# Picking the third tile inside attention, with all chunk steps in preparation and the picking rounds

### What does this kernel compute?

```python
sim = einsum('bnhd,pkhd->pbnhk', q, pk_keys)
scores, idx = top_k(sim, 16)
index = (idx[0][..., :, None] + (idx[1] * 64)[..., None, :])      # 256 candidates
score = (scores[0][..., :, None] + scores[1][..., None, :])
final_scores, pk_idx = top_k(score, 16)
ind = take_along_axis(index, pk_idx) + head_offset
w = softmax(final_scores)
k = einsum('bnhk,bnhkd->bnhd', w, keys_table[ind])
v = einsum('bnhk,bnhkd->bnhd', w, values_table[ind])
attn = softmax(where(causal, einsum('bihd,bjhd->bhij', q * 64**-0.5, k), -max))
h = h + einsum('bhij,bjhd->bihd', attn, v) @ Wo
# fourth layer: the gradient of a small network's loss over h, one AdamW step, then retrieval
# fifth layer: a mixture of 8 experts
```

### What was edited?

VectorE's `pick_rows` becomes a generator that yields at 18 places. Rounds 0 and 1 run it through; for tile 2 attention advances it by one piece after the first head's maximum and two pieces in each head, and the gradient runs its last piece. ScalarE copies each tile's similarities from PSUM into SBUF, and the picks read them there. The stage after attention is gone; the similarities of tile 2 are computed ahead of attention, and the takes of tile 0 go into the fills with those of tiles 1 and 2.

```diff
-FILL_TURN = ((0, 1), (0, 1))
-FILL_GRADIENT = ((3, 1), (1, 1), (0, 1), (3, 1), (1, 0), (1, 0))
-FILL_PREPARE = ((1, 1), (1, 0), (1, 1), (1, 0), (2, 1), (1, 1), (1, 0), (1, 1), (2, 1))
-FILL_PICKS = (((19, 5), (4, 1)), ((18, 5), (4, 1)))
-FILL_LAST = (45, 12)
+FILL_TURN = ((0, 3), (0, 2))
+FILL_GRADIENT = ((0, 2), (0, 2), (0, 1), (0, 1), (0, 2))
+FILL_PREPARE = ((1, 1), (1, 1), (1, 1), (1, 1), (2, 1), (1, 1), (2, 1), (1, 1), (2, 1))
+FILL_PICKS = (((22, 6), (4, 1)), ((23, 6), (4, 1)))
+FILL_LAST = (53, 14)
...
 (TensorE)
             def fill(b, steps, groups):
                 for i in range(max(steps, groups)):
                     if i < groups:
-                        take_group(b, 1 + at_group[0] // GROUPS, at_group[0] % GROUPS)
-                        at_group[0] = (at_group[0] + 1) % (2 * GROUPS)
+                        take_group(b, at_group[0] // GROUPS, at_group[0] % GROUPS)
+                        at_group[0] = (at_group[0] + 1) % (NT * GROUPS)
                     if i < steps:
                         dense_steps(b, 1)
...
-            def gradient(b, turned_picks, fills=()):
+            def gradient(b, following):
...
-                between()
+                if following:
+                    turn_ranks(b + 1)
+                    fill(b + 1, *FILL_TURN[0])
                 pe.wait_ge(s["ml_n"], b + 1)
-                picks_taken(turned_picks)
                 turned(sims[:, 1], s["nTm_mm"])
-                between()
+                if following:
+                    pair_scores(b + 1)
+                    fill(b + 1, *FILL_TURN[1])
...
                     for f in FILL_PICKS[t]:
                         fill(b, *f)
                     turn_picks(b + 1, t)
-                attention(b, b * NT + (NT + 2))
                 similarities(b + 1, 2)
-                take_first(b + 1)
-                fill(b + 1, *FILL_TURN[0])
+                attention(b, b * NT + (NT + 2), True)
                 turn_picks(b + 1, 2)
-                dense_inputs(b + 1)
-                gradient(b, b * NT + 2 * NT, FILL_GRADIENT)
+                gradient(b, True)
...
 (ScalarE)
+            def keep_similarities(b, t):
+                act.wait_ge(s["sim_mm"], b * NT + t + 1)
+                nc.scalar.copy(rest.rearrange("p g k -> p (g k)"), sims[0:P].rearrange("p c k -> p (c k)")).then_inc(s["sim_kept"], 1)
...
                 for t in range(2):
+                    keep_similarities(b + 1, t)
                     fill(b, *FILL_PICKS[t][0])
                     soften(b + 1, t)
                     fill(b, *FILL_PICKS[t][1])
                     turn_weights(b + 1, t)
-                attention(b)
-                keep(b + 1)
-                soften(b + 1, 2)
-                take_first(b + 1)
-                fill(b + 1, *FILL_TURN[0])
+                keep_similarities(b + 1, 2)
+                attention(b, (b + 1, 2))
                 turn_weights(b + 1, 2)
-                dense_inputs(b + 1)
-                gradient(b, FILL_GRADIENT)
+                log_sums(b + 1)
+                gradient(b, True)
...
 (VectorE)
             def spread_weights(b, t):
                 dve.wait_ge(s["wT_done"], b * NT + t + 1)
+                if not (isinstance(b, int) and b == 0):
+                    dve.wait_ge(s["freed"], b * (NT * GROUPS) + ((t + 1 - NT) * GROUPS + RING))
...
-            def attention(b):
+            def attention(b, picking=iter(())):
...
                 softmax_max(0)
+                next(picking, None)
                 for h in range(H):
...
                     last.then_inc(s["s_norm"], 1)
                     if h + 1 < H:
                         softmax_max(h + 1)
+                    next(picking, None)
+                    next(picking, None)
...
                 for t in range(2):
-                    pick_rows(b + 1, t)
-                attention(b)
-                for t in range(2):
+                    for _ in pick_rows(b + 1, t):
+                        pass
                     spread_weights(b + 1, t)
-                pick_rows(b + 1, 2)
-                spread_weights(b + 1, 2)
-                dense_inputs(b + 1)
-                gradient(b)
+                picking = pick_rows(b + 1, 2)
+                attention(b, picking)
+                gradient(b, picking)
```

More of the change, by code:

```diff
@@ L57 @@
 FAR = 1024.0
-FILL_TURN = ((0, 1), (0, 1))
-FILL_GRADIENT = ((3, 1), (1, 1), (0, 1), (3, 1), (1, 0), (1, 0))
-FILL_PREPARE = ((1, 1), (1, 0), (1, 1), (1, 0), (2, 1), (1, 1), (1, 0), (1, 1), (2, 1))
-FILL_PICKS = (((19, 5), (4, 1)), ((18, 5), (4, 1)))
-FILL_LAST = (45, 12)
-assert all(sum(f[k] for f in FILL_TURN + FILL_GRADIENT + FILL_PREPARE + FILL_PICKS[0] + FILL_PICKS[1]) == (STEPS + 1, 2 * GROUPS)[k] for k in range(2))
+FILL_TURN = ((0, 3), (0, 2))
[3 more added lines that the diff above has]
+FILL_LAST = (53, 14)
+FILLS = FILL_TURN + FILL_GRADIENT + FILL_PREPARE + sum(FILL_PICKS, ())
+assert sum(f[0] for f in FILLS) == STEPS + 1 and sum(f[1] for f in FILLS) == NT * GROUPS
 HID, E = 256, 8
@@ L242, in tower @@
         dense = bank("dense", 2)
-        places = sims[0:P, 0, 0:H * K].bitcast(U32).rearrange("p (h k) -> p h k", k=K)
-        codes = sims[0:P, 0, 128:128 + 2 * HD * K].bitcast(U32).rearrange("p (h a r) -> p h a r", h=HD, a=2)
+        place_banks = (sims[0:P, 0], sims[0:P, 0], dense[0:P, 1])
         names = """loaded_first loaded fold_mm fold_done prep tapd x_in tok_mm tok_act tok_sq conv h0_done ln_stats
             ln_var ln_std ln_inv ln_n nT_mm nT_done ml_stats ml_var ml_std ml_inv ml_n nTm_mm nTm_done qk_mm
-            v_done rope_a rope_b rope_done ret_mm ret_done mix_mm h1_done sim_mm sim_read fdiff fexp fsum
+            v_done rope_a rope_b rope_done ret_mm ret_done mix_mm h1_done sim_mm sim_kept sim_read fdiff fexp fsum
             frec wgt_done tw_mm wT_done next_ready idx_taken wbd_done kept freed kv_done vo_mm vo_done q_mm
@@ L473, in dense_step, with turn_ranks @@
                         last.then_inc(s["acc_mm"], 1)
-            def dense_inputs(b):
+            def turn_ranks(b):
                 for h in range(HD):
@@ L480, in dense_inputs, with pair_scores @@
                 last.then_inc(s["rank_mm"], 1)
-                fill(b, *FILL_TURN[1])
+            def pair_scores(b):
                 pe.wait_ge(s["rank_done"], b + 1)
@@ L567, in similarities @@
                 else:
-                    pe.wait_ge(s["sim_read"], b * NT + t)
+                    pe.wait_ge(s["sim_kept"], b * NT + t)
                 for c in range(2):
@@ L603, in take_group @@
                 last.then_inc(s["freed"], 1)
-            def take_first(b):
-                for g in range(GROUPS):
-                    take_group(b, 0, g)
             at_group = [0]
@@ L614, in fill, with attention @@
                     if i < groups:
-                        take_group(b, 1 + at_group[0] // GROUPS, at_group[0] % GROUPS)
-                        at_group[0] = (at_group[0] + 1) % (2 * GROUPS)
+                        take_group(b, at_group[0] // GROUPS, at_group[0] % GROUPS)
+                        at_group[0] = (at_group[0] + 1) % (NT * GROUPS)
                     if i < steps:
                         dense_steps(b, 1)
-            def attention(b, turned_picks):
+            def attention(b, turned_picks, following):
                 pe.wait_ge(s["kv_done"], b * (2 * NT) + 2 * NT + 1)
@@ L650, in attention @@
                 queries(0)
+                if following:
+                    pe.wait_ge(s["sim_kept"], b * NT + 2 * NT)
                 scores(0)
@@ L665, in attention @@
                 mix(H - 1).then_inc(s["o_mm"], 1)
-            def gradient(b, turned_picks, fills=()):
-                fills = iter(fills)
+            def gradient(b, following):
+                fills = iter(FILL_GRADIENT if following else ())
                 def between():
                     fill(b + 1, *next(fills, (0, 0)))
-                between()
+                if following:
+                    turn_ranks(b + 1)
+                    fill(b + 1, *FILL_TURN[0])
                 pe.wait_ge(s["ml_n"], b + 1)
-                picks_taken(turned_picks)
                 turned(sims[:, 1], s["nTm_mm"])
-                between()
+                if following:
+                    pair_scores(b + 1)
+                    fill(b + 1, *FILL_TURN[1])
                 pe.wait_ge(s["nTm_done"], b + 1)
@@ L705, in gradient @@
                 last.then_inc(s["g_mm"], 1)
+                between()
             def retrieve(p, chosen):
@@ L764, in _ @@
             prepare(0)
-            for t in range(2):
+            for t in range(NT):
                 similarities(0, t)
                 turn_picks(0, t)
-            similarities(0, 2)
-            take_first(0)
+            turn_ranks(0)
             fill(0, *FILL_TURN[0])
-            turn_picks(0, 2)
-            dense_inputs(0)
+            pair_scores(0)
+            fill(0, *FILL_TURN[1])
             for f in FILL_GRADIENT:
@@ L791, in _ @@
```

(97 more changed lines are left out.)

### Where does the old version spend its time?

One profiled execution on the slowest core, in us unless ns is written; L12 is line 12 of the kernel. 1 busy time (PEld: TensorE's weight loads), 2 busy tenths in 40 slices (PEclk: granted clock), 3 DMA queues, 4 the chain that ended last, 5 costly groups with the idle time before them and its releaser, 6 DMA issues.

```text
span 6938.0 us, 89815 instructions
## 1 busy us (share of the span) xinstructions
PE 5992.2 (86%) x25104; PEld 4187.5 (60%) x25104; DVE 3254.5 (47%) x14110; ACT 2045.9 (29%) x4406; POOL 4305.2 (62%) x4574
## 2 busy tenths in 40 slices
PE   3698998989898898989889898989889888997867
PEld 2566665665666566566656656666666666665533
DVE  6354452536445253645535364543526354450156
ACT  0132322323232332323233232323223232322322
POOL 2776757667575757757575775757576675757200
PEclk9875766768575676757576675857667685766667
DMA  1211212112121212212121221212121121212000
GB/s 39 78 52 45 55 40 55 45 49 53 43 53 39 55 42 53 53 42 53 40 55 40 55 53 42 53 40 56 40 55 48 47 53 42 53 40 54 16 20 13
DMA packets 165436, 321.94 MB, mean 46 GB/s; under 512 B 82140, under 2 KB 88884, under 8 KB 164718
## 3 DMA queue, kind: packets, MB, share of 16 engines
q0 software_dynamic: 144384, 295.20, 16.2%
q1 hardware_dynamic: 20158, 19.80, 1.0%
q10 hardware_dynamic: 304, 0.07, 0.0%
HBM read 310.17 MB, written 4.61 MB: 45 GB/s over the span
## 4 chain that ended last, share of the span: by engine, by line
PE 58%; DVE 23%; issue 8%; POOL 5%; ACT 4%; DMA 1%; DVEq 0%; ACTq 0%; POOLq 0%; SPq 0%
PE gath L601 9%; PE accu L470 7%; PE dense L460 6%; POOL store L420 5%; PE sims L640 5%; PE accu L646 5%; PE work L529 3%; PE work L633 3%; PE work L628 2%; DVE picks L1203 2%; DVE idxf L1207 2%; DVE picks L1212 2%; DVE ranks L1216 2%; PE dense L461 2%; PE dense L455 2%
## 5 line engine op out<-in xcount | busy, mean ns | idle before, releaser
L420 POOL DMA_INDIRECT store<-in,idx_now x4512 | 4288.5, 950 | 2039.0 <-issue 1361.1
L601 PEld LDWEIGHTS gath<-wbd,store 128*128 128x128 f32 (+1 forms) x9024 | 1653.3, 283 | 367.3 <-issue 248.4
L601 PE MATMUL gath<-wbd,store 128*128 128x8 f32 (+1 forms) x9024 | 1644.9, 322 | 175.2 <-DMA store<-in,idx_now 94.7
L470 PE MATMUL accu<-dense_w,store 128*128 128x375 f32 x2048 | 960.3, 555 | 1.8
L843 ACT ACTIVATE past<-dense,edge 128x375 bf16<-128x375 f32 x1024 | 589.3, 575 | 1033.8 <-PE dense L455 1030.6
L460 PE MATMUL dense<-parts_f,hot 128*128 128x375 bf16 x3072 | 779.8, 369 | 63.9 <-ACT dense_w L851 60.6
L460 PEld LDWEIGHTS dense<-parts_f,hot 128*128 128x128 bf16 x3072 | 286.9, 105 | 490.8 <-issue 411.7
L851 ACT ACTIVATE dense_w<-dense 128x375 f32<-128x375 f32 x1024 | 496.0, 484 | 281.9 <-PE dense L461 268.2
L470 PEld LDWEIGHTS accu<-dense_w,store 128*128 128x128 f32 x2048 | 426.8, 223 | 98.4 <-issue 50.8
L646 PEld LDWEIGHTS accu<-shared 125*125 125x125 f32 x1536 | 332.0, 328 | 152.8 <-issue 150.3
L455 PE MATMUL dense<-ranksT,hot 128*128 128x375 bf16 x1008 | 366.8, 364 | 58.2 <-ACT past L843 58.2
(11 more groups left out here) (268 smaller groups left out, 6631.7 us busy)
## 6 DMA issues: line engine op xcount, KB each, us to landing
store<-in,idx_now POOLq DMA_INDIRECT x4512
x_in<-in SPq DMA_DIRECT2D x16, 187.5 KB, 3.4
store<-in SPq DMA_DIRECT2D x1, 2048.0 KB, 8.3
queries_kept<-n3T SPq DMA_DIRECT2D x16, 93.8 KB
h_saved<-h SPq DMA_DIRECT2D x16, 93.8 KB
store<-queries_kept SPq DMA_DIRECT2D x16, 93.8 KB, 2.3
store<-h_saved SPq DMA_DIRECT2D x16, 93.8 KB
out<-store SPq DMA_DIRECT2D x16, 93.8 KB
```

Of the source, the lines that this page charges most:

```text
L420: nc.gpsimd.indirect_dma_start(rows[0:slots, r * PER + i, :], None, kv_table, bass.IndirectOffsetOnAxis(ap=idx_now[0:slots, at:at + 1], ax ...
L470: last = mm(accu[:, 0, 0:S], table[:, h, c, :], dense_w[:, (i - 1) % 2, :], start=(c == 0), stop=(c == CHUNKS - 1))
L601: last = mm(gath[:, 0, at:at + 8], rows[0:slots, r * PER + i, :], wbd[0:slots, t * GATHERS + n, :], start=True, stop=True)
```

### How long did it take before?

| | |
|---|---|
| time, median of 3 runs | 6,940.37 us (6,934.91 to 6,947.83) |
| profiled execution: its own time | 6,939.84 us |
| its span | 6,938.0 us |
| TensorE matmuls busy | 5,992.2 us, 86% |
| GpSimd busy | 4,305.2 us, 62% |
| VectorE busy | 3,254.5 us, 47% |
| ScalarE busy | 2,045.9 us, 29% |
| chain that ended last | TensorE 58%, VectorE 23%, issue 8%, GpSimd 5% |
| granted TensorE clock, mean | 0.689 of full speed |

### What did the forecast say?

TensorE and GpSimd's gathers were taken as the bounds: 263 us to the 35th group, 28 of steps, then 8, 3, 3, 3, 100 and 4.5 make about 412 us an iteration; 240 plus some 30 more gives 7,200 us, range 7,030 to 7,320.

### What happened to the run time?

Slower: a run takes 1.4% more time than it did.

The changed kernel takes 7,037.67 us (median of 6 runs, 7,032.59 to 7,042.53) against 6,940.35 us for the kernel before in the same session: a ratio of 1.0141 with a 95% interval of 1.0128 to 1.0154. That is 97 us slower. The direction was as forecast; the size forecast was 260 us.

What follows compares the result with a forecast made beforehand.

Steps and rivals of the forecast that it cites:

- the 20 that the prediction gave TensorE alone: Whole iteration: if TensorE alone set its length, it would shrink by some 20 us; this faster side had chance 0.14.
- Takes restart only after attention, and the 35th group cannot land earlier than 263 us behind the first take: After attention: GpSimd paces everything; with nine groups ready, 26 more groups take 263 us before the 35th lands.
- Steps behind the 35th take are on the path, 18 at 1.55 us, 28 us in all: Round 1: 18 chunk steps run behind the 35th take, at 1.55 us each, adding 28 us.
- The time won is spent waiting for rows in rounds 0 and 1: Rounds 0 and 1: time won goes into waiting for gathered rows, leaving an iteration of about 412 us, 16 more.
- Attention takes 100 us, and similarities 3 ahead of it: Attention with the picks of tile 2 laid in: about 100 us, after similarities of 3 us.
- VectorE's idle time at the start of attention: Start of attention: VectorE idles for the first 19 us.
- The other terms of the sum: Round 1 to next first take: last fill 8 us, take 3, turning 3, and 4.5 to the next first take.
- A pass of before is 396.1 us: Kernel before, whole iteration: 396.1 us, with TensorE busy for 355.0 of them.
- 412 - 396 = 16 us a pass: Whole iteration: about 412 us after the change, 16 more than before; fifteen iterations give 240 us.
- The ends cost some 30 us: First and last batch: serial picks of the first and the longer last fill cost some 30 us together.

### Why was the prediction right in direction and too large?

The forecast was some 260 us more: each of the 15 passes 16 us longer, and 30 us more at the two ends, rounded to 7,200 us. Measured are 97 us: a pass 3.0 us longer, and 56 us at the ends. A restart is the first gather that GpSimd issues after its long stand in attention; a pass runs from one restart to the next and is given as the mean of fourteen.

The main cause is the one that was forecast: the changed kernel's pass is paced by GpSimd, which issues a gather every 1.25 us. With every second gather left out, its pass fell from 402.8 to 374.5 us, while the kernel before, treated the same way, kept its pass (399.8 and 399.4 us). Without that pace the change would have won 25 us a pass (399.4 to 374.5), near the 20 that the prediction gave TensorE alone; the pace takes 28 back. In whole kernels the change wins 325 us with half of the gathers (6,789.2 to 6,463.8 us) and loses 97 with all of them.

Point by point:

- *Takes restart only after attention, and the 35th group cannot land earlier than 263 us behind the first take.* Right. In the pass that starts at 3,861.75 us the 35th take begins at 4,121.91, 260.2 us later; it stays at 259.0 and 259.7 us when five chunk steps are moved out of round 0 or round 1. The issue of a gather is not its landing: ahead of that take the chain of waits has 2.52 us of DMA behind the last issue of GpSimd. The Trainium skill says the same in "Perfetto Trace Analysis", section "DMA Instruction — SWDGE (GPSIMD)": the end that the profiler reports is that of writing the descriptors, not of moving the data. The trace agrees in that the data landed 2.52 us behind the record; what the end of the record stands for, no run here shows.
- *Steps behind the 35th take are on the path, 18 at 1.55 us, 28 us in all.* Right: from the end of that take (4,125.5) to the next (4,154.5) are 29 us. Taking five of the steps out of this stretch made the pass 6.75 us shorter and the whole kernel 0.18% faster than the kernel before; taking five out of round 0 did nothing to the pass.
- *The time won is spent waiting for rows in rounds 0 and 1.* Right in place, but the waits are only part of it. With every second gather left out, the two rounds fall by 29.9 us in the mean. TensorE's waits for gathers were 16.5 us a pass; the other 13.7 us are longer matmuls, at a lower granted clock. Round 0's matmuls were busy for 68.9 us at 0.78 and for 59.3 us at 0.93 with every second gather left out, round 1's for 65.0 and 60.9 us. The prediction had no term for the clock.
- *Attention takes 100 us, and similarities 3 ahead of it.* This is the term of the sum that was mis-sized: the two take 93.95 us. VectorE's idle time at the start of attention was set at 19 us, as before the change, where TensorE starts attention at a granted clock of 0.50. After the change attention starts while the clock is still high. The windows of this idle time and of the heads, in one pass of before and, below them, in one of after:

```profile
2514.20:2533.80 19.60, 15.18 (x58) 12.30 (x58) 0.60 (x3) 2.80 (x7) 14.72 (x17) 0.50 0.19 50
2533.80:2599.40 65.60, 62.49 (x201) 43.84 (x201) 24.54 (x64) 22.53 (x71) 23.44 (x25) 0.50 0.10 27
...
2553.70:2568.40 14.70, 11.37 (x55) 8.57 (x54) 0.45 (x1) 3.15 (x5) 11.35 (x12) 0.66 0.21 54
2568.40:2646.45 78.05, 64.18 (x201) 44.27 (x200) 69.69 (x302) 21.98 (x72) 30.31 (x32) 0.50 0.11 28
```

The idle time is 14.7 us at a clock of 0.66, the heads take 78.05 us where 81 were left for them, and the similarities 1.7 instead of 3. That is 9 of the 13 us by which the lengthening of a pass was overestimated. The other terms of the sum miss by up to 3 us each and nearly cancel.
- *A pass of before is 396.1 us.* The other 4 us. It was one pass, read from the start of one round 0 to the next, and the shortest of fourteen, which run from 396.1 to 402.6 us; the mean, from restart to restart of GpSimd, is 399.77 us. So 412 - 396 = 16 us a pass was in fact 402.8 - 399.8 = 3.0.
- *The ends cost some 30 us.* They cost 56: 34.6 us up to the first restart counted, where the three picks of the first batch now run before any take (the first take is at 234 us instead of 183, and the first pass makes up 17 of those 51), and 21.6 us behind the last one. There six more steps stand behind the last take, worth 9 us (59.4 us instead of 50.1). Most of the other 12 are in the last stage, which the change does not touch: it took 306.4 us at a granted clock of 0.76 before, and 318.0 us at 0.72 after. That it belongs to the change is not shown: in the four variants that were run besides it lies between 311.5 and 314.0 us.

The fourteen passes counted give 42 us, and the ends 56. So the passes were forecast some 198 us too dear and the ends 26 us too cheap. That the sign came out as forecast was also luck: a loss of 28 us a pass against a gain of 25 leaves 3, more than half of the 97 us stands at the ends, and five chunk steps in another place turned the sign.

### What carries over to other kernels?

Where one engine issues at a fixed pace into a ring, measure the loop through it, from its restart after a full ring to the next, before any stage is shortened: work taken off another engine is won only as far as that loop allows. In such a loop, work placed behind the last late arrival costs nearly its full length (6.75 us for five steps of 1.55), and here the same work placed ahead of it cost nothing; moving five of 65 chunk steps across that point turned a loss of 1.4% into a gain of 0.2%. When a difference of a few microseconds a pass is multiplied by the number of passes, take the pass from many of them, not from one.

### What did the runs show of the hardware that was not expected?

Where TensorE waited for gathers, it lost nearly as much again by a lower clock: in the mean of fourteen passes, 16.5 us of waits and 13.7 us of longer matmuls in rounds 0 and 1. In round 0 of the changed kernel its longest wait was 4.33 us, and the takes behind such waits ran at half clock (3.55 us for sixteen matmuls against 1.85). The mean granted clock of round 0 was 0.78, and 0.93 with every second gather left out. That the waits alone set it is not shown: the kernel before had no such waits and a mean of 0.83 in its round 0, and one round 0 of the changed kernel with half of the gathers stood at 0.80. The Trainium skill, in "TensorE: Matmul & The Clock Gate", Part 1, tells of the same two levels, 1.2 GHz when idle and 2.4 GHz when kept busy; the two durations of the takes, 3.55 and 1.85 us, agree with that.
